# A mixed MoE and attention kernel: the first unit's turned rows in another PSUM bank, new engine orders, and 28 more filler matmuls in the first unit

**Trace summary.** One profiled execution on the slowest core, in us unless ns is written; L12 is line 12 of the kernel. 1 busy time (PEld: TensorE's weight loads), 2 busy tenths in 40 slices (PEclk: granted clock), 3 DMA queues, 4 the chain that ended last, 5 costly groups with the idle time before them and its releaser, 6 DMA issues.

```text
span 215.0 us, 3884 instructions; the slowest of 8 cores (208.2 to 215.0 us)
## 1 busy us (share of the span) xinstructions
PE 189.0 (88%) x1356; PEld 137.2 (64%) x1356; DVE 163.9 (76%) x447; ACT 112.6 (52%) x234; POOL 38.7 (18%) x43
## 2 busy tenths in 40 slices
PE   0893799964799999999999999999999999977984
PEld 0872784442666756666767787666887778755661
DVE  3878980299972999586999998517598878899874
ACT  3529747741578227765195265975363324444641
POOL 7444776571000000020001100100110110120201
PEclk9999555595569999999999999999999999999999
DMA  6885889626591004260200000000100000000001
GB/s 95 190 259 194 192 259 276 159 43 256 138 372 48 0 0 156 63 135 2 49 3 2 0 0 9 2 0 23 31 0 3 0 2 2 3 0 0 24 27 49
DMA packets 10139, 16.46 MB, mean 77 GB/s; under 512 B 2024, under 2 KB 7560, under 8 KB 9864
## 3 DMA queue, kind: packets, MB, share of 16 engines
q1 hardware_dynamic: 8856, 14.64, 24.4%
q10 hardware_dynamic: 1264, 1.57, 2.6%
HBM read 12.44 MB, written 2.88 MB: 71 GB/s over the span
## 4 chain that ended last, share of the span: by engine, by line
PE 64%; DVE 22%; ACT 5%; DMA 4%; issue 3%; POOL 0%; SPq 0%; ACTq 0%; DVEq 0%
PE GU L1298 20%; PE Y L1318 11%; PE OD L1249 8%; DVE mneg L868 6%; PE GU L1306 4%; PE S L1225 3%; DMA late<-in_w 3%; PE S L1193 2%; PE Y L1143 2%; PE S L1348 1%; ACT kmask L727 1%; DVE late L1080 1%; PE S L1367 1%; DMA xr<-in_x 1%; DVE late L1028 1%
## 5 line engine op out<-in xcount | busy, mean ns | idle before, releaser
L1298 PE MATMUL GU<-wgu_h,yT_split 128*128 128x512 f32 (+1 forms) x144 | 53.8, 423 | 0.6 <-ACT work L693 0.5
L1318 PE MATMUL Y<-wd,work 128*128 128x256 f32 x136 | 34.4, 380 | 0.0
L647 ACT ACTIVATE E<-S 128x1024 f32<-128x1024 f32 x30 | 29.5, 1026 | 7.6 <-PE S L1225 3.3
L1298 PEld LDWEIGHTS GU<-wgu_h,yT_split 128*128 128x128 f32 x144 | 27.6, 196 | 7.6 <-issue 0.8
L868 DVE TENSOR_REDUCE mneg<-S 128x4 f32<-128x1024 f32 x26 | 30.9, 1219 | 0.3
L1298 PE MATMUL GU<-wgu_l,yT_split 128*128 128x512 f32 (+1 forms) x72 | 28.3, 393 | 0.0
L684 ACT ACTIVATE work<-GU 128x256 f32<-128x256 f32 (+1 forms) x36 | 13.2, 374 | 28.2 <-PE GU L1298 28.2
L945 DVE SCALAR_TENSOR_TENSOR work<-work,GU 128x256 f32<-128x256 f32 (+1 forms) x36 | 14.5, 402 | 17.1 <-ACT work L684 17.1
L1318 PEld LDWEIGHTS Y<-wd,work 128*128 128x128 f32 x136 | 24.0, 191 | 2.6
L569 POOL TENSOR_TENSOR wgu_l<-late,wgu_h 128x1024 fp32r<-128x1024 f32 (+1 forms) x9 | 20.3, 2269 | 14.1 <-ACT wgu_h L605 14.1
L693 ACT COPY work<-GU 128x256 f32<-128x256 f32 (+1 forms) x36 | 13.0, 362 | 14.4 <-PE GU L1306 14.4
(11 more groups left out here) (209 smaller groups left out, 330.2 us busy)
## 6 DMA issues: line engine op xcount, KB each, us to landing
late<-in_w_gu SPq DMA_DIRECT2D x8, 512.0 KB, 6.4
wd<-in_w_d SPq DMA_DIRECT2D x1, 2176.0 KB, 8.5
aug<-rows SPq DMA_DIRECT2D x8, 192.0 KB
late<-in_w SPq DMA_DIRECT2D x1, 1408.0 KB, 6.0
rows<-xs SPq DMA_DIRECT2D x4, 256.0 KB, 4.0
aug<-rows ACTq DMA_DIRECT2D x4, 192.0 KB
taken<-od_sb SPq DMA_DIRECT2D x24, 32.0 KB, 2.0
late<-in_w SPq DMA_DIRECT2D x1, 640.0 KB, 5.5
```

What stands on the lines that cost most here:

```text
L647: act.activation(E[m % 2][:, g0:g0 + 2, :, :].rearrange("p a b c -> p a (b c)"), score_buffer(u, "X", k)[:, :, :], ACT.Exp, scale=float(DH ...
L1298: ins = pe.matmul(GU[m % 2][:, 0:width], b[:, c, :], a[:, at:at + width], start=(i == 0), stop=(i == len(parts) - 1))
L1318: ins = pe.matmul(Y[:, 0:L], hT[m % 3][:, i * P:(i + 1) * P], wd[:, e, :], start=(e == 0), stop=(e == NX - 1))
```

**Old kernel.**

| | before |
|---|---|
| time, median of 2 runs | 216.84 us (216.59 to 217.09) |
| the profiled execution | 216.89 us, span of its slowest core 215.0 us |
| spans of the 8 cores | 208.2 to 215.0 us |
| TensorE busy (slowest core) | 189.0 us, 88% of the span |
| VectorE busy | 163.9 us, 76% |
| ScalarE busy | 112.6 us, 52% |

**Task.**

```python
x = x + L0_xattn(layernorm(x), ctx, ctx, gamma)       # 8 heads, softmax over 256 positions, head width 8
x = x + L0_ffn(layernorm(x), gate_w, bias, w_gate, w_up, w_down, sw_gate, sw_up, sw_down)
        # router: top 4 of 16 experts, and one shared expert; SwiGLU 256 -> 128 -> 256
x = x + L1_xattn(layernorm(x), ctx, ctx, W_q, W_k, W_v, W_o)   # 8 heads over 64 rows
x = x + L1_ffn(layernorm(x), w1, w2, w3)              # BitNet: 8-bit rows, ternary weights, 256 -> 704 -> 256
```

**Patch.** Three things change together. The turned rows and the router's logits of unit 0 (steps `0R1` and `0R3`) no longer take a buffer of the ring, but lie in bank Y, where the fillers and the down projections also write. All engines get a new order. The fillers of unit 0 go from 19 to 47: from 9 to 23 ahead of the first transposed scores (`0X0`), from 5 to 6 between those and the quotient rows (`0G0`), and from 4 to 17 between the quotient rows and the first turned expert (`0T0`), fifteen of them between `0G0` and `2K0`. The new orders of ScalarE, VectorE and GpSimd are left out below except that on ScalarE `0E0` now stands ahead of `0Q1` (absolute sums of w3), and on VectorE `0Q0` now stands behind `1H7`, not ahead of it.

```diff
--- before
+++ after
@@ ORDER @@
     "SP": """
-    0N0 0N1 3N1 2N0 0L0 1N1 1N0 2N1 0I1 3N0 0L1 0L3 0L4 0L2 0L5 0L6 2A2 0L7 2A3 0L8 0I0 2P0 0L10 0L11 1M0 0L9 2M0
-    3A2 3A3 1G0 3P0 2G0 3M0 3G0 0D25 1D25 2D25 3D25
+    0N0 0N1 1N0 0L0 1N1 0I1 2N0 0L1 2N1 3N0 0L2 0L3 0L5 3N1 0L4 0L6 0L7 0L8 2A2 2A3 0I0 2P0 0L10 0L11 1M0 0L9 3A2
+    2M0 3A3 1G0 3P0 2G0 3M0 3G0 0D25 1D25 2D25 3D25
     """,
...
     "PE": """
-    0O0 0O1 0K0 0W0 0H0 0C2 1C2 0W42 0H2 0H4 0H6 0W3 1K0 0W35 0W30 0W5 0W4 0M0 0W46 0W37 0X0 0W32 0W36 0W43 0W39 0X2
-    0V0 0X4 0V1 0X6 0W33 0V2 1H0 0V3 1H2 0G0 0W31 0W40 2K0 1H4 1H6 0R1 0R3 1M0 2H0 0E0 0E1 1X0 0W41 0W38 0T0 0W20
-    0S0 0T1 1X2 0E2 1V0 1X4 0E3 0T2 0Z0 2H2 0E4 0Z1 2H4 0T3 0Z2 0E5 2H6 0T4 1V1 0E6 2M0 0Z3 1X6 0T5 0Z4 1V2 1V3 2X0
-    0T6 0E7 0E8 2X2 2V0 0T7 0Z5 2X4 0T8 0Z6 0Z7 0Z8 2X6 2V1 2V2 0C3 1R1 0C4 1R3 2V3 3H0 1E0 1E1 0C6 2C2 1T0 0C7 1E2
-    1T1 1E3 1T2 1Z0 3K0 0C10 1E4 3H2 1T3 1Z1 1E5 1Z2 3H4 1T4 1Z3 1E6 1T5 2R1 1Z4 3H6 1E7 2R3 1T6 1Z5 1E8 1T7 1Z6 3M0
-    0D11 2E0 0D12 0D14 1T8 1Z7 2E1 3X0 2T0 1Z8 2E2 2T1 3X2 3V0 2T2 2E3 3X4 2Z0 2E4 2T3 3V1 3X6 2E5 1C3 3V2 3V3 1C4
-    2T4 2T5 2Z1 2Z2 2Z3 1C6 2E6 3C2 1C7 2T6 2Z4 2E7 2Z5 2E8 2T7 3R1 2Z6 3R3 2T8 3E0 3E1 2Z7 3T0 2Z8 3T1 3E2 3Z0 3E3
-    3T2 0D24 1C10 3E4 2C3 3T3 3Z1 2C4 3T4 3Z2 3E5 3E6 2C6 3Z3 3T5 1D11 2C7 3T6 3E7 2C10 3E8 1D12 1D14 3Z4 3T7 3Z5
-    3T8 3Z6 3Z7 3Z8 2D11 3W0 2D12 3C3 2D14 3C4 0D25 3W34 3C6 3W31 3W42 3C7 3C9 3C8 1D24 3W36 2D24 1D25 3W33 3D11
-    3W40 3W30 3D12 3D14 3W39 3W41 3W20 3W37 3W38 2D25 3W32 3W35 3D24 3D25
+    0O0 0O1 0W0 0W48 0K0 0H0 0C2 1C2 0H2 0W49 0W60 0W44 0W50 0W35 0W31 0H4 0W47 0W53 0W39 0W55 0W45 0W43 0H6 0W57
+    1K0 0W38 0W61 0W51 0W58 0W54 0W40 0W42 0M0 0W56 0X0 0W33 0W46 0W41 0X2 0V0 0X4 0V1 0X6 0V2 1H0 0W52 0W59 0V3 1H2
+    0W37 0G0 0W70 0W71 0W72 0W73 1H4 0W74 0W75 0W76 0W77 0W78 1H6 0W79 0W80 0W81 0W82 0W83 0W84 2K0 0R1 0R3 1M0 0E0
+    2H0 0E1 1X0 0W36 0W32 0T0 0W20 0T1 1X2 1V0 0E2 1X4 0E3 0S0 0T2 2H2 0Z0 0E4 0Z1 2H4 0T3 0Z2 0E5 2H6 0T4 1V1 0E6
+    2M0 0Z3 1X6 0Z4 0T5 1V2 1V3 2X0 0T6 0E7 0E8 2X2 2V0 0T7 0Z5 2X4 0T8 0Z6 0Z7 0Z8 2X6 2V1 2V2 0C3 1R1 0C4 1R3 2V3
+    3H0 1E0 1E1 1T0 0C6 1E2 0C7 1T1 2C2 1T2 1E3 0C10 1Z0 3K0 1E4 3H2 1T3 1Z1 1E5 1T4 1Z2 3H4 1Z3 1E6 1T5 2R1 1Z4 3H6
+    1E7 2R3 1T6 1Z5 1E8 1T7 1Z6 3M0 0D11 2E0 0D12 0D14 1T8 1Z7 1Z8 2E1 2T0 3X0 2E2 2T1 2Z0 3X2 2E3 2T2 1C3 3V0 3X4
+    2E4 2T3 3V1 3X6 2E5 3V2 3V3 1C4 2T4 2Z1 2T5 2Z2 2Z3 2E6 1C6 3C2 1C7 2T6 2Z4 2E7 2E8 2Z5 3R1 2Z6 2T7 2T8 3R3 1C10
+    3E0 3E1 2Z7 3T0 2Z8 3E2 3T1 0D24 3Z0 3E3 2C3 3T2 3Z1 3E4 3T3 2C4 3E5 3T4 3Z2 3E6 2C6 3T5 3Z3 2C7 1D11 3E7 3T6
+    2C10 1D12 3E8 3T7 3Z4 1D14 3Z5 3T8 3Z6 3Z7 3Z8 2D11 3W0 3W30 2D12 3C3 2D14 3C4 0D25 3W41 3W38 3C6 3C7 3C9 3C8
+    1D24 2D24 1D25 3W35 3D11 3W33 3D12 3D14 3W31 3W36 3W20 2D25 3W34 3W42 3D24 3D25
     """,
...
@@ -100,11 +101,11 @@
 C_RING, D_RING = (2, 3, 4, 6, 7, 10), (11, 12, 14, 24, 25)
 
 
-def buffers_of(stage, k):
+def buffers_of(u, stage, k):
 
     if stage in "HX":
         return 2
-    return int(stage in "OKMGS" or stage == "R" and k in (1, 3) or stage == "C" and k in C_RING
+    return int(stage in "OKMGS" or stage == "R" and u > 0 and k in (1, 3) or stage == "C" and k in C_RING
                or stage == "D" and k in D_RING)
 
 
@@ -115,7 +116,7 @@
     for u, stage, k in steps:
         if (u, stage, k) == (0, "E", 0):
             lent = False
-        for step in range(k, k + buffers_of(stage, k)):
+        for step in range(k, k + buffers_of(u, stage, k)):
             buffer = turn % (3 if lent else 2)
             users[(u, stage, step)] = buffer, held[buffer]
             held[buffer] = (u, stage, step)
@@ -425,6 +426,8 @@
             return [(signal.sem, signal.at(*place)) for signal, *place in s]
 
         def score_buffer(u, stage, k):
+            if (u, stage) == (0, "R"):
+                return Y[:, :].rearrange("p (o n) -> p o n", o=1)
             return S_all[score_user[(u, stage, k)][0]]
 
         def run(eng, handlers):
@@ -1143,6 +1146,8 @@
                 pe.matmul(idle, ones[:, :], ones[:, :], start=True, stop=True)
 
             def score_turn(u, stage, k):
+                if (u, stage) == (0, "R"):
+                    return score_buffer(u, stage, k)
                 before = score_user[(u, stage, k)][1]
                 if RING and before is not None:
                     for sem, value in score_read(*before):
```

More of the change, by code:

```diff
@@ L50 @@
     "SP": """
-    0N0 0N1 3N1 2N0 0L0 1N1 1N0 2N1 0I1 3N0 0L1 0L3 0L4 0L2 0L5 0L6 2A2 0L7 2A3 0L8 0I0 2P0 0L10 0L11 1M0 0L9 2M0
-    3A2 3A3 1G0 3P0 2G0 3M0 3G0 0D25 1D25 2D25 3D25
+    0N0 0N1 1N0 0L0 1N1 0I1 2N0 0L1 2N1 3N0 0L2 0L3 0L5 3N1 0L4 0L6 0L7 0L8 2A2 2A3 0I0 2P0 0L10 0L11 1M0 0L9 3A2
+    2M0 3A3 1G0 3P0 2G0 3M0 3G0 0D25 1D25 2D25 3D25
     """,
     "POOL": """
-    0I0 0I1 0A0 0U0 0I2 1A0 0U1 0U2 0I3 2A0 3A0 0U3 0U4 0U5 0U6 0U7 0U8 0R0 0C0 1R0 2R0 0D2 1C0 0D17 3R0 2C0 1D2 2D2
-    1D17 3C0 3D2 2D17 3D17
+    0I0 0I1 0A0 0U0 1A0 0I2 0U1 0I3 0U2 0U3 2A0 3A0 0U4 0U5 0U6 0U7 0U8 0R0 0C0 1R0 2R0 0D2 1C0 3R0 2C0 1D2 0D17 2D2
@@ L57 @@
+    1D17 3C0 2D17 3D2 3D17
     """,
     "ACT": """
[L59 to L62, removed]
@@ L63 @@
-    3X0 3X1 2E2 0D16 2T1 3X2 3X3 2T2 2E3 3X4 3X5 2T3 3X6 3X7 1C3 2E4 2E5 3G0 0D28 1C5 2T4 2T5 1C6 2E6 3C2 2T6 2E7
-    2E8 3R2 2T7 3R3 2T8 3E0 3E1 3T0 3T1 3E2 3E3 3T2 0D24 3E4 2C3 3T3 3T4 3E5 2C5 3E6 2C6 3T5 1D11 3T6 3E7 3E8 1D12
-    1D14 3T7 3T8 1D16 1D28 2D11 2D12 3C3 2D14 2D16 2D28 3C5 3C6 1D24 2D24 3D11 3D12 3D14 3D16 3D28 3D24
+    0A2 0A3 0U0 0O0 1A2 0K0 1A3 0U1 1P0 0C2 1C2 0U2 0U3 1P1 2A2 1K0 0U4 0U5 1P2 2A3 0X0 0X1 0X2 0X3 0X4 0X5 0X6 0U6
+    0X7 0U7 0G0 3A2 0U8 0R2 2K0 0R3 0Q0 0E0 0Q1 0E1 1X0 1X1 0T0 1X2 1X3 3A3 0T1 0E2 1X4 1X5 0E3 0T2 0E4 0T3 0E5 0T4
@@ new lines @@
+    0E6 1X6 1X7 0T5 1G0 2X0 0T6 2X1 0E7 0E8 2X2 2X3 0T7 2X4 0T8 2X5 2X6 2X7 0C3 1R2 1R3 2G0 0C5 1E0 1T0 0C6 1E1 1E2
+    1T1 2C2 1T2 1E3 3K0 1E4 1T3 0Q3 1T4 1E5 0Q4 1T5 1E6 2R2 2R3 1T6 1E7 0Q5 1T7 0D11 1E8 0D12 0D14 1T8 2E0 2T0 2E1
+    3X0 3X1 2T1 2E2 0D16 3X2 3X3 2T2 2E3 1C3 3X4 3X5 2T3 2E4 3X6 3X7 2E5 3G0 2T4 1C5 2T5 2E6 1C6 2T6 3C2 2E7 2E8
+    0D28 3R2 2T7 3R3 2T8 3E0 3E1 3T0 3T1 3E2 0D24 3E3 3T2 2C3 3E4 3T3 3E5 3T4 2C5 3E6 3T5 2C6 1D11 3E7 3T6 1D12 3E8
+    1D14 3T7 1D16 3T8 1D28 2D11 2D12 3C3 2D14 2D16 2D28 3C5 3C6 1D24 2D24 3D11 3D12 3D14 3D16 3D28 3D24
@@ L66 @@
     """,
     "DVE": """
[L68 to L77, removed]
@@ L78 @@
-    3D3 3D4 3D5 3D7 3D8 1D25 2D20 3D6 3D9 3D13 3D15 3D16 2D23 3D28 3D18 3D19 3D21 3D22 3D26 3D27 2D25 3D17 3D20 3D23
-    3D25
+    0A0 0I1 0A1 0A2 1A0 0A3 0I0 0I4 0O1 1A2 1A1 0H0 0I3 2A0 0H1 0I5 1A3 0H2 0H3 0H4 0H5 0H6 0H7 2A2 0M0 2A1 3A0 0I2
+    2A3 1H0 1H1 1H2 1H3 0F0 1H4 0R0 1H5 0R1 1H6 1H7 0Q0 0R2 0R4 3A2 1M0 0R5 0R6 2H0 2H1 0E0 0Y0 0E1 0Y1 3A1 0E2 3A3
+    0Y2 0S0 0E3 2H2 2H3 0Y3 0E4 2H4 2H5 0Y4 2H6 2H7 0E5 2M0 0E6 0Y5 0Y6 0Q3 0Q4 0E7 0Y7 0E8 0Y8 0Q5 1F0 0J0 0C0 1R0
+    0C1 1R1 1R2 0C4 1R4 1R5 3H0 1E0 1Y0 3H1 1R6 1E1 0C6 1Y1 1E2 0C7 1Y2 0C9 2F0 2R0 1E3 0C10 1Y3 2R1 1E4 3H2 1Y4 3H3
@@ new lines @@
+    0D0 1E5 3H4 1Y5 3H5 1E6 0D3 0D4 3H6 1Y6 3H7 1E7 0D5 1Y7 0D7 0D8 2R2 2R4 2R5 3M0 0D6 1E8 0D9 1Y8 0D12 0D10 0D14
+    2R6 0D13 0D15 2E0 2Y0 1J0 2E1 2Y1 1C0 2E2 2Y2 1C1 2E3 2Y3 2E4 2E5 0D16 2Y4 2Y5 1C4 2E6 1C6 2Y6 0D28 3F0 3R0 1C7
+    2E7 3R1 2E8 2Y7 2Y8 0D17 1C9 3R2 3R4 0D18 0D19 3R5 0D21 3R6 3E0 3Y0 0D22 3E1 0D26 0D27 1C10 2J0 3Y1 2C0 3E2 2C1
+    3Y2 3E3 1D0 3Y3 3E4 1D3 3Y4 2C4 0D20 1D4 3E5 1D5 3Y5 1D7 3E6 1D8 2C6 3Y6 2C7 1D6 1D9 2C9 3E7 2C10 3Y7 2D0 1D10
+    1D12 2D3 3E8 2D4 3Y8 1D13 1D14 2D5 1D15 1D16 2D7 1D17 2D8 1D28 0D23 1D18 1D19 2D6 3J0 2D9 3C0 2D10 1D21 2D12 3C1
@@ L80 @@
+    2D13 1D22 1D26 2D16 2D14 2D15 3C4 2D17 2D28 2D18 2D19 0D25 2D21 3C6 1D27 2D22 3C7 2D26 1D20 2D27 3C10 3D0 3D3
+    2D20 3D4 1D23 3D5 3D7 3D8 2D23 1D25 3D6 3D9 3D13 3D15 3D16 3D28 3D18 3D19 3D21 3D22 3D26 3D27 3D17 2D25 3D20
+    3D23 3D25
     """,
     "PE": """
-    0O0 0O1 0K0 0W0 0H0 0C2 1C2 0W42 0H2 0H4 0H6 0W3 1K0 0W35 0W30 0W5 0W4 0M0 0W46 0W37 0X0 0W32 0W36 0W43 0W39 0X2
-    0V0 0X4 0V1 0X6 0W33 0V2 1H0 0V3 1H2 0G0 0W31 0W40 2K0 1H4 1H6 0R1 0R3 1M0 2H0 0E0 0E1 1X0 0W41 0W38 0T0 0W20
```

**Outcome.** The kernel now needs 2.6% more time.

| | before | after |
|---|---|---|
| time, median | 216.75 us (10 runs) | 222.45 us (11 runs) |
| single executions | 215.62 to 217.12 us, and one of 236.89 | 218.31 to 224.47 us |
| ratio to before | 1 | 1.0257, 95% interval 1.0218 to 1.0296 |
| the profiled execution | 216.89 us | 222.45 us |
| spans of the 8 cores | 208.2 to 215.0 us | 212.1 to 220.6 us |

The change makes the kernel 2.6% slower. An execution now and then takes 230 us or more, with the cores of one die at a lower clock (0.81 to 0.85 in one of 233.90 us of before), and since the ratios leave such executions out they are not exactly the quotients of the medians. The kernel after has none above 224.47 us and still spreads over 6 us, and the profiled execution is the middle one.

A forecast was written before the change was run, and what follows sets the result against it. TensorE at half clock was taken to bound the slowest core's first 65 us. From 216.8, regaining 6.8 us plus perhaps 1 to 2 gives about 208; with some taken off, 209.5 us, range 205.5 to 214.5.

The forecast's parts named there:

- term of 6.8 us for the clock's dips: First 65 us, slowest core: TensorE's late return to full clock costs about 6.8 us, regained if both dips go.
- Fillers in VectorE's stretch: Behind the quotient rows, 13 fillers (3.4 us) in some 6 us idle; the second dip gives perhaps 1 to 2 us.
- Moving the turned rows out of the ring: Unit 0's turned rows leave the ring: removes a wait of a few tenths of a us at most.
- The strongest way to the other side: Clock falls anyway; fillers ahead of transposed scores cost 7.3 us in 4.4 us gaps: near 220 us; slower, chance 0.07.

**Why the prediction was wrong.**

The prediction was 209.5 us, from 205.5 to 214.5, with 0.68 on faster; the kernel took 222.45 us and is slower by 2.57% (2.18 to 2.96%).

**The main cause.** The kernel is slower because one small step of VectorE comes later. VectorE clears the last rows of the place of the weights w3 before their load may be sent, and the new order puts that clearing behind one more reduction. In the traces it starts 3.2 us behind the normalised rows instead of 1.7, w3 is first used 9.5 us behind them instead of 7.3 (means of the cores). ScalarE holds an expert and unit 1's exponentials behind w3, TensorE is left with a gap (2.72 us of work in 60 to 66 us on the slowest core), and then works at half clock to about 71 us. Of that gap 2.10 us is a wait for the maxima of unit 1's scores, a small transfer that SyncE sends 1.38 us behind the load of w3 (2.62 before), and 1.18 us the wait that goes back to ScalarE and w3.

With that one step put back and all the rest of the change kept, the kernel took 217.48 us, 1.0003 times before (0.9957 to 1.0048), where the whole change is 1.0257; three of its eleven executions still took 219.05 us or more. With that step alone moved in the kernel before, it took 219.94 us against 216.43, again with a wait for the maxima (1.67 us) and half clock behind it on the slowest core. So the step is shown as the cause both ways; how the load delays the maxima is read from the traces. The prediction did not price this term at all: it had the moved step in its material, and the landing of w3 in the chain of waits of before, and never joined the two.

**The forecast's term of 6.8 us for the clock's dips ("If both dips go, the 6.8 us come back").** This is the step that failed in the forecast's own sum. The difference between two cores of before (215.0 and 208.2 us, one late and one early back at full clock) was taken as the price of a dip that fillers would remove. The early dip did go: from 20 to 25 us the slowest core has 1.00 after, and 0.67 before. But both dips came back later. On four cores (1, 3, 4 and 7) the first exponentials start at 28.8 us or later, and the clock of 30 to 40 us is 0.50 to 0.83. On the slowest core ScalarE waits 0.98 us for a group of the experts' weights, sends the fetch of unit 1's rows at 26.97 us, when they have landed, needs to 29.21 us for its four sends, and starts the first exponential at 29.62. TensorE idles 2.31 us ahead of the work at 30.69, which waits for that exponential with no filler beside it, and runs at half clock to 44 us. The copy of the first sums starts at 43.6 us on the slowest core, against 42.9. With that fetch sent by SyncE (and the clearing put back) the clock in 30 to 40 us was 1.00 on six cores instead of one, and the copy 1.9 us earlier on average (37.9 against 39.8 us); but the time was 0.9973 of before (0.9936 to 1.0009), and on the slowest core ScalarE then waited 4.04 us for the weights w1 and w2. So the fillers by themselves didn't remove the dip on the slow cores, and where it was gone on six of eight cores, the 6.8 us did not come. How much of the earlier start reached the end isn't settled: the interval meets that of the same kernel without this edit.

The Trainium skill, on DMA: Bandwidth & Descriptors, in "Issuing engines are not separate DMA queues", says that transfers sent by ScalarE and SyncE run on the same 16 engines, and that sending from several saves only the sender's time. The run with the fetch sent by SyncE fits: it took the wait and the four sends (2.24 us on the slowest core of after) off ScalarE, and the transfers still shared the core's 16 DMA engines, whose share over 30 to 40 us was 0.69 to 0.99 on its cores.

**Fillers in VectorE's stretch: right that they cost nothing there, wrong that they bring anything.** Thirteen more fillers were counted at 3.4 us in some 6 us of idle time. The stretch from the copy of unit 0's sums to its normalised rows, which VectorE sets, is 8.6 us both after and before. Fifteen fillers in that place alone, in the kernel before, gave 217.11 us, 0.9991 (0.9961 to 1.0021), although they held the clock at 1.00 past 52 us: the dip that they removed lay in a stretch that VectorE sets and had cost nothing that these runs can see, and half clock came at 56 to 60 us all the same. The changed kernel without its fifteen there took 218.90 to 221.91 us, 1.0152 (1.0052 to 1.0252); their part in the loss stays open.

**"Moving the turned rows out of the ring takes a wait of a few tenths away at most."** Inside the whole change this size was not tried alone; unit 0's first expert waits 0.45 us there. By itself the move isn't a small gain but a loss: the bank alone in the kernel before took 219.47 us, 1.0131 (1.0072 to 1.0189), since the shifted ring made the first expert wait 3.40 us for a reduction of unit 2's scores in its bank. The new order has that expert ahead of those scores, which by the traces is what takes this wait away.

**The strongest way to the other side** was named as 220 us, near the measured time, but by fillers running at half clock ahead of the transposed scores. That didn't happen: from 15 to 25 us the clock is 1.00 on the slowest core, six fillers (x12) take 1.60 us, 0.27 each as was estimated, and VectorE is busy for 9.96 of those 10 us. The loss came from elsewhere.

The Trainium skill, on TensorE: Matmul & The Clock Gate, in "HAM oscillation — how this bites in real kernels", describes a matmul kernel whose wait for a DMA between two bursts of matmuls was long enough that each next burst began at half clock. The rows here show the same sequel: the granted clock is 0.50 in 66 to 70 us, behind the waits for the maxima and for w3.

What stays open: whether the late clearing costs more in the new order than in the old. It cost 3.5 us in the old one; in the new one the difference of the two ratios, 0.0254, is 5.5 us of 216.8, but by the means of all executions under 230 us it is 0.0188, or 4.1 us. The fillers and the rest of the order were not taken apart further.

**What to carry to other kernels.**

Where a change rewrites the order of all engines, read the chain of waits of before, list its links that are not the engine you care for (here a load that waits for a 0.27 us clearing on VectorE), and look first where the new order puts them. A half-clock stretch costs where TensorE sets the pace and cost nothing measurable here where VectorE did (0.9991 with fifteen fillers in it), so price a filler by the stretch in which the dip would land next, not by the one it leaves. And take the difference between two cores of one run as a bound on what a cause is worth only once you know what made the slow core late. In the kernel before, the slow core's fetch of unit 1's rows went out at 26.54 us and that of fast core 1 at 24.57, a difference whose cause the forecast did not trace.

**What the runs showed of the hardware that was not expected.**

- A gap is paid twice: as idle time, and then on the work behind it. On core 3 after, the granted clock is still 1.00 in 62 to 64 us, while TensorE is busy for 0.78 of 2 us, and it is 0.50 in 66 to 70 us, when it is busy throughout. The gap of 2.31 us ahead of the work at 30.69 us had the same sequel: 1.00 in 25 to 30, 0.52 in 30 to 40.
- A step that starts 1.5 us later (3.2 us behind the normalised rows and not 1.7) moved the time by 3.5 us in the old order, more than twice its delay. The mean of the eight cores grew by 2.0 us only; the slowest core grew by 3.4, and in the profile it alone waits for unit 1's maxima.
- A load that is sent earlier need not land earlier: unit 1's last rows were sent at 18.29 us on core 3 after and landed 8.66 us later; on core 0 before they were sent at 21.25, and the fetch behind them went out at 26.54, only 0.43 us ahead of the 26.97 of after. The DMA engines' share from 20 to 25 us had risen from 0.63 to 0.95.
